# Eight gathers of A on two queues instead of three

### What does this kernel compute?

```python
B_req, A_req = B[ids], A[ids]                       # one adapter for each of 8 elements
Bx = einsum('bni,bri->bnr', x, B_req)               # rank 16
cond = einsum('bnr,bor->bno', Bx, A_req)
result = einsum('bnd,od->bno', cond, W_base) + b_base
probs = softmax(einsum('bnd,ed->bne', cond, W_gate))
route_w = top-2 of probs, divided by their sum, as weights of the 8 experts
h = einsum('bnd,erd->bner', cond, A_ffn)
delta = einsum('bner,eor->bno', h * route_w[..., None], B_ffn)
return x + result + delta
```

### Which lines change?

Batch elements 0 to 3 are gathered by the sync engine, 4 to 7 by ACT. GpSimd gathers none and reads no ids; its semaphore goes, and ACT and VectorE wait for the two semaphores that are left.

```diff
-SP_GATHERS, ACT_GATHERS, POOL_GATHERS = (0, 1, 2), (3, 4, 5), (6, 7)
+SP_GATHERS, ACT_GATHERS = (0, 1, 2, 3), (4, 5, 6, 7)
...
         @block.gpsimd
         def _(pool):
-            pool.wait_ge(ids_loaded, 16)
-            for b, index in load_ids(pool, POOL_GATHERS):
-                gather_a(pool, b, index, a_pooled)
-
             pool.wait_ge(tables_loaded, 16 * N_TABLES)
...
# ACT, ahead of its packing, and VectorE, ahead of its own:
             act.wait_ge(a_first, 16)
-            act.wait_ge(a_loaded, 16 * (BATCH - len(POOL_GATHERS) - 1))
-            act.wait_ge(a_pooled, 16 * len(POOL_GATHERS))
+            act.wait_ge(a_loaded, 16 * (BATCH - 1))
```

More of the change, by code:

```diff
@@ L177, in adaln_ffn_kernel @@
         a_first = sem("a_first")
-        a_pooled = sem("a_pooled")
         be_loaded = sem("be_loaded")
@@ L474, in _ @@
             dve.wait_ge(a_first, 16)
-            dve.wait_ge(a_loaded, 16 * (BATCH - len(POOL_GATHERS) - 1))
-            dve.wait_ge(a_pooled, 16 * len(POOL_GATHERS))
+            dve.wait_ge(a_loaded, 16 * (BATCH - 1))
             pack_a(0, 1, dve.tensor_copy).then_inc(a_dve, 1)
```

### What did one profiled run look like?

How to read it: one execution, slowest core, us unless ns; L and a number is a source line. 1 busy time by engine, 2 the same in 40 slices (tenths; PEclk the granted TensorE clock), 3 DMA queues, 4 the chain that set the end, 5 groups by cost and what they waited for, 6 DMA issues and landing times.

```text
span 240.1 us, 2935 instructions
## 1 busy us (share of the span) xinstructions
PE 233.1 (97%) x1137; PEld 100.7 (42%) x1137; DVE 127.0 (53%) x260; ACT 35.1 (15%) x68; POOL 22.2 (9%) x48
## 2 busy tenths in 40 slices
PE   7799999999999999999999999999999999999993
PEld 3344653433543444444343534343344354354441
DVE  0101220200655364394783990986298489569984
ACT  2200102312200400102300104400430000010000
POOL 2001010010011000100020030012001201101000
PEclk9999999999999999999999999999999999999999
DMA  5999999999999999999999999988989985824996
GB/s 195 373 410 426 412 426 423 416 419 419 423 416 420 424 419 422 427 422 354 364 384 426 426 399 426 400 341 289 357 319 352 349 351 240 364 97 190 390 382 263
DMA packets 15680, 88.57 MB, mean 369 GB/s; under 512 B 2162, under 2 KB 4594, under 8 KB 5682
## 3 DMA queue, kind: packets, MB, share of 16 engines
q1 hardware_dynamic: 10082, 58.00, 60.5%
q0 software_dynamic: 4128, 29.62, 30.2%
q10 hardware_dynamic: 1456, 0.75, 1.1%
HBM read 54.82 MB, written 33.55 MB: 368 GB/s over the span
## 4 chain that ended last, share of the span: by engine, by line
PE 94%; DMA 3%; ACTq 1%; DVE 1%; issue 0%; DVEq 0%
PE out_ps L686 31%; PE g_ps L626 23%; PE g_ps L686 16%; PE bx_ps L655 12%; PE out_ps L641 3%; PE tok_ps L663 3%; DMA m_sb<-A 2%; PE out_ps L636 2%; PE tok_ps L701 2%; PE bx_ps L669 1%; DMA ids_sb<-ids 1%; PE g_ps L641 0%; ACTq L235 0%; ACTq L228 0%; DVE x_sb L574 0%; PE g_ps L636 0%
## 5 line engine op out<-in xcount | busy, mean ns | idle before, releaser
L686 PE MATMUL out_ps<-zt_sb,m_sb 128*128 128x512 f32 x168 | 77.7, 597 | 0.0
L574 DVE SCALAR_TENSOR_TENSOR x_sb<-out_ps,bias_sb,x_sb 128x512 f32<-128x512 f32 x74 | 53.5, 748 | 15.1 <-PE out_ps L686 11.0
L626 PE MATMUL g_ps<-m_sb,a_sb 128*128 128x512 f32 x128 | 57.0, 596 | 1.3 <-DVE a_sb L239 1.3
L686 PEld LDWEIGHTS out_ps<-zt_sb,m_sb 128*128 128x128 f32 x168 | 31.0, 190 | 39.1 <-issue 35.5
L686 PE MATMUL g_ps<-zt_sb,m_sb 128*128 128x512 f32 x86 | 41.9, 599 | 0.0
L626 PEld LDWEIGHTS g_ps<-m_sb,a_sb 128*128 128x128 f32 x128 | 23.6, 190 | 29.7 <-issue 29.1
L574 DVE SCALAR_TENSOR_TENSOR x_sb<-g_ps,bias_sb,x_sb 128x512 f32<-128x512 f32 x37 | 27.3, 748 | 13.7 <-PE g_ps L686 12.0
L655 PE MATMUL bx_ps<-x_sb,b_sb 128*32 128x512 f32 x224 | 26.0, 595 | 0.0
L686 PEld LDWEIGHTS g_ps<-zt_sb,m_sb 128*128 128x128 f32 x86 | 15.7, 190 | 19.3 <-issue 17.6
L370 POOL DMA_DIRECT2D out<-x_sb x24 | 12.8, 532 | 101.9 <-DVE x_sb L574 101.9
L413 ACT ACTIVATE m_sb<-out_ps 128x512 f32<-128x512 f32 x28 | 14.5, 603 | 26.7 <-PE out_ps L641 26.7
(11 more groups left out here) (79 smaller groups left out, 100.5 us busy)
## 6 DMA issues: line engine op xcount, KB each, us to landing
x_sb<-xT SPq DMA_DIRECT2D x28, 1024.0 KB, 12.7
out<-x_sb POOLq DMA_DIRECT2D x24, 1024.0 KB, 8.6
m_sb<-WT SPq DMA_DIRECT2D x16, 1024.0 KB, 11.9
out<-x_sb SPq DMA_DIRECT2D x7, 512.0 KB, 3.5
m_sb<-xT SPq DMA_DIRECT2D x3, 1024.0 KB, 15.2
out<-m_sb POOLq DMA_DIRECT2D x3, 1024.0 KB, 8.2
m_sb<-EgT SPq DMA_DIRECT2D x1, 1088.0 KB, 8.7
be_sb<-BeT SPq DMA_DIRECT2D x1, 1024.0 KB, 10.3
```

What stands on the lines that cost most here:

```text
L574: dve.scalar_tensor_tensor(out=x, in0=out_bank[OUT_BANK[n]][:, :], scalar=bias_sb[:, c:c + 1], in1=x, op0=ALU.add, op1=ALU.add).then_inc(o ...
L626: mm = pe.matmul(g_ps[q % 2][:, :], a_sb[:, c, :, :].rearrange("p b r -> p (b r)"), w_ring[:, s, i, :], start=(c == 0), stop=(c == CH - 1))
L686: pe.matmul(out_bank[OUT_BANK[n]][:, :], m_sb[:, b // STRIPS, c // QC, b % STRIPS, (c % QC) * P:(c % QC + 1) * P], zt_sb[:, b % Z_SLOTS, : ...
```

### How fast was the old version?

| what | before |
|---|---|
| time, median of 3 | 241.55 us |
| profiled execution: own time / span | 241.77 / 240.1 us |
| TensorE busy | 233.1 us (97%) |
| chain that ended last | PE 94%, DMA 3%, ACT's sequencer 1%, DVE 1% |
| zero matmuls of TensorE | from 1.62 us, 7.17 us long |
| gathers issued by the sync engine | 3, from 3.17 us over 1.39 us |
| gathers issued by ACT | 3, from 3.20 us over 1.41 us |
| gathers issued by GpSimd | 2, from 3.62 us over 1.22 us |
| first megabyte of W | issued at 1.29 us, landed after 4.8 us |
| next three of W | issued from 7.22 us on |
| granted clock of TensorE | 1.00 in every stretch |

### What happened to the run time?

The edit hardly moved the run time (+0.3%).

The changed kernel takes 242.31 us (median of 12 runs, 241.82 to 243.45) against 241.52 us before (12 runs, 241.25 to 242.12). The ratio is 1.003 with a 95% interval of 1.002 to 1.0041: about 0.8 us slower.

The account below looks back on a forecast made before the run. TensorE was taken to bound the kernel, released by the last gather's landing. Weights held back 0.4 us and ACT's 0.4 us more or less were taken as even: 241.5 us, range 240.8 to 242.3 us.

Parts of the forecast that it names:

- The end moves by as much as the last landing moves, one for one: TensorE multiplies without gaps from 10.13 us, released by packing A after the last gather; later landing, equally later end.
- Last landing at about 9.65 us: Last of the eight gathers, on ACT's queue: 9.68 us before, about 9.65 us forecast, time unchanged within 0.1 us.
- A fourth gather on ACT: Fourth issue on ACT's queue: costs about 0.47 us (1.41 us for three), so sent at about 4.8 us.
- GpSimd's share: Transfers between 7 and 10 us: GpSimd's queue still had 0.24 MB to move; ACT's was to gain from it.
- The working for this queue: ACT's queue, 0.13 MB more: with half to all of the freed share, 0.4 us more or 0.4 us less.
- the 2 us more: ACT's queue gaining nothing of GpSimd's 0.24 MB: 0.13 MB more at 0.063 MB/us needs 2 us more.
- Nothing else of the change is on the path: Whole kernel: apart from the last gather's landing, no part of the change affects the end.
- The feared way to be slower: ACT's queue keeps its small share, fourth gather lands at about 10.7 us, kernel takes 242.5 us; chance of slower 0.17.

### Why was the prediction wrong?

**The main cause.** The kernel became slower mainly because GpSimd's program became shorter, not because its gathers run on other queues. Its last instruction fetch of 8 KB, at about 229 us and hidden behind TensorE's work before, now comes at about 241.1 us, behind the last of the kernel's own instructions at 240.0 us. (A queue of the profile, number 14, carries these fetches.) The time outside the profiled span rose from 1.65 to 2.30 us. With nine tiny memsets on GpSimd and the gathers left on two queues it was 1.78 us and the kernel took 241.74 us; with the gathers back on three queues and GpSimd's program made shorter in another way it was 2.16 us and the kernel took 242.30 us; with nine memsets on VectorE instead it stayed at 2.27 us. Where the fetch falls is worth 0.51 to 0.52 us of the 0.79 us, whichever engines gather. That the end waits for the fetch is inferred from these times: no trace shows an instruction behind the span. The page "Runtime: NRT & Kernel Launch" of the Trainium skill says under "Instruction fetch mechanics" that each engine fetches its program in blocks by itself while it runs, and that the cost of a block's end is mostly hidden. The traces agree inside the span: TensorE works on beside the fetch at 229 us. With the fetch behind the end the time outside the span was 0.5 us longer.

**"The end moves by as much as the last landing moves, one for one."** It fits the two profiled executions: the last landing of a gather went from 9.68 to 9.61 us and the span from 240.1 to 240.0 us. So small a difference proves little, as the profile of another kernel with three queues (GpSimd's program made shorter) had 9.43 us, and those of the three other kernels with two queues (memsets added) had 9.45, 9.70 and 10.25 us. At 10.25 us it did not hold one for one: the span was 242.4 us, 2.4 us more for a landing 0.64 us later, as TensorE's granted clock fell to 0.50 (last section). Over all runs the spans can't be told apart either: medians of 239.8 to 240.15 us for the six kernels, whether three engines gather or two.

**"Last landing at about 9.65 us."** The number came out, at 9.61 us, but not by its steps, so that was in part luck. A fourth gather on ACT was to be sent at 4.8 us; it was sent at 4.24 us, as the reading of the ids took 0.50 us instead of 0.93 us. It then took 5.37 us to land, where the sum left it about 4.85 us. ACT's queue did gain from GpSimd's share, as assumed: 0.28 MB from 7 to 10 us against 0.19 MB. The working for this queue was off, too: with 0.13 MB more to move, half to all of the freed 0.08 MB/us makes it 0.1 us more to 0.8 us less, not 0.4 us either way, and with none of it the 2 us more would put the landing at 11.7 us, not 10.7 us.

**"Nothing else of the change is on the path."** This is the step that failed. The diff also took instructions out of GpSimd's program, and the prediction put that at nothing; it was worth about 0.5 us behind the end. The profile of the kernel before had a row for it, five instruction fetches of queue 14 in the span, but the prediction didn't ask whose fetch comes last and whether it stays inside the span. The feared way to be slower, an ACT queue that lands its fourth gather at 10.7 us, would have come to 242.5 us; the 242.31 us measured look like it, but the median span shows that it isn't what happened.

**What stays open.** Of the 0.65 us outside the span 0.13 us did not follow the fetch: 1.78 against 1.65 us with it inside the span, 2.30 against 2.16 us with it behind. All kernels without gathers on GpSimd have it. In them the kernel's first transfer is issued 0.76 us after the span's start instead of 0.88 us, so a part of the start may only have moved from inside the span to outside; this wasn't tried. Counted from that transfer, the last landing is at 8.85 us in the changed kernel and at 8.80 us before. The median spans differ by 0.15 us (240.05 against 239.9 us), which the spread of the runs doesn't let one call a difference.

### What carries over to other kernels?

When time and span move apart, look outside the span: compare the time less the span of both kernels and count the instruction fetches in the page's list of queues. Taking instructions off an idle engine is not free by itself; here an engine with 21 us of work in 240 us set the last 0.5 us, and two memsets on it gave it back (1.78 us outside the span against 2.30 us). So where a change that removes or adds instructions is worth a few tenths of a microsecond, run it once more with the engine's program padded to its old length.

### What did the runs show of the hardware?

The reading of the ids into registers took 0.93 us on ACT when three engines read the same tile at once and 0.50 us when two did, though it was three numbers in the first case and four in the second. The other kernels agree: 0.92 us on ACT with three readers, 0.50 to 0.51 us with two.

With the gathers on two queues a few executions were clearly longer: five of 44 had spans of 241.0 us or more, up to 242.4 us, against none of 54 with three queues (at most 240.8 us). Three of the five, with spans of 242.1 to 242.4 us, have a mean granted clock of 0.993; every other execution has 0.996 or more. One of the three was profiled, the kernel with nine memsets on VectorE. Its last gather landed at 10.25 us, and TensorE's row there is (start us, us, and in brackets the idle time before):

```profile
10.74 19.10 PE L625 MATMUL g_ps<-m_sb,a_sb 128*128 128x512 f32 x40 [2.42 <-DVE a_sb L240]
```

Its windows from 8 to 20 us (busy time of PE, PEld, DVE, ACT, POOL, then the granted clock, the DMA share and GB/s):

```profile
8.00:10.00 2.00, 0.33 (x1) 0.00 (x0) 0.00 (x0) 0.00 (x0) 0.00 (x0) 1.00 0.78 202
10.00:12.00 2.00, 1.25 (x2) 0.64 (x3) 1.02 (x3) 1.15 (x2) 0.00 (x0) 0.80 0.95 397
12.00:14.00 2.00, 2.00 (x4) 0.84 (x3) 0.00 (x0) 0.00 (x0) 0.00 (x0) 0.50 1.04 426
14.00:16.00 2.00, 2.00 (x6) 0.79 (x5) 0.00 (x0) 0.00 (x0) 0.00 (x0) 0.84 1.00 409
16.00:20.00 4.00, 4.00 (x11) 1.85 (x10) 0.91 (x4) 0.00 (x0) 1.00 (x6) 1.00 1.06 408
```

After 2.42 us without a matmul TensorE's granted clock fell to 0.50, its lower level of 1.2 GHz. The idle time is that long for two reasons: the gather landed 0.64 us later than in the changed kernel's own profile, and the zero matmuls ended sooner, at 8.33 us against 9.67 us. Over the three windows from 10 to 16 us the shares of 0.80, 0.50 and 0.84 make (0.20 + 0.50 + 0.16) x 2 us = 1.7 us lost, and the first 40 matmuls took 19.10 us; they took 17.41 us in the changed kernel's own profile, where the idle time was 0.41 us, and in the kernel before, where it was 1.34 us. A landing that is 0.6 us late, behind zero matmuls that ended early, thus came with 0.6 us and 1.7 us more. Whether two queues make such landings more frequent was not tested by an experiment of its own.
